# Causal attention: scores and row maxima interleaved one by one, one exponential per head, and a short reciprocal

## The edit

- TensorE's slot has six positions: score and tile(s), score and tile(s), `tops`, score and tile(s), score and tile(s), `bottoms`. The simulation is gone: the tiles are spread evenly, four in each slot in the steady groups, one at each of the four score positions.
- The scores lie in a ring of four single banks, each waited for and signalled by itself; ScalarE takes one exponential for each head.
- GpSimd's sum of two slots waits for the exponentials of the odd slot and the `tops` of the slot before it, no longer for the `tops` of the odd slot.
- The sums of a step are the same in each group of 32 partitions. In place of four reciprocals over [128, 128], VectorE transposes [128, 512] in blocks of 32, takes the reciprocal of 16 columns, and transposes these back, repeated 32 times. This stands in slot 2 of the next step, where the four pieces stood in slots 1 to 3.

```diff
-PIECES = {(1, 3): 0, (2, 1): 1, (2, 3): 2, (3, 1): 3}
+POSITIONS = 6
+SCORE_AT = {0: 0, 1: 1, 3: 2, 4: 3}
+TOP_AT, BOTTOM_AT = 2, 5
+TILE_AT, TURN_AT = (0, 1, 3, 4), 3
+READ_BOTTOM, TURN_BOTTOM, INVERT_BOTTOM, SPREAD_INVERSE = (2, 0), (2, 1), (2, 3), (2, 4)
+SIDE_BANKS, SCORE_BANKS = 2, 4
...
+    def place(x, marks):
...
-                while x < cap and (len(out[-1][quarter]) < 2 and read[-2] <= pe + patience or
-                                   quarter == 3 and x < due[p + 1]):
-                    out[-1][quarter].append(x)
-                    pe = max(pe, read[-2]) + 0.216 * width(x) + (0.05 if width(x) < 1 else 0)
-                    dve = max(dve, pe + SIGNAL) + 0.07 + 0.53 * width(x)
-                    read = [read[-1], dve + BACK]
+                for _ in range((wanted * (k + 1) + n // 2) // n - (wanted * k + n // 2) // n):
+                    assert x < cap
+                    out[-1][at].append(x)
                     x += 1
                     if step_tile(x)[1] == 0:
...
-    none_due = [0] * (len(slots) + 1)
-    for patience in [0.01 * n for n in range(200)]:
-
-
-        lead = (total - tiles[0]) // 2 + 4
-        for _ in range(4):
-            x, steady, pending = place(lead, total + lead, patience, none_due)
-            lead = max(lead, total - taken(steady, last_due))
-        if x == total + lead and lead + taken(steady, last_due) >= total and not pending:
-            break
-    else:
-        raise AssertionError("no plan")
-    due = climb([(0, 2 * tiles[0]), (2, sum(tiles[:2])), (third_due, sum(tiles[:3])), (last_due, total),
-                 (len(slots), total + lead)])
-    x, first, pending = place(2 * tiles[0], total + lead, patience, due)
-    assert x == total + lead and not pending
+    ends = len(slots)
+    lead = total // 2
+    steady, pending = place(lead, climb([(0, lead), (ends, total + lead)]))
+    assert not pending
+    first, pending = place(2 * tiles[0], climb([(0, 2 * tiles[0]), (2, sum(tiles[:2])), (third_due, sum(tiles[:3])),
+                                                (last_due, total), (ends, total + lead)]))
+    assert not pending
...
-                pool.wait_ge(tops_done, slot_no(i, ls, j) + 1)
+                if positive(slot_no(i, ls, j)):
+                    pool.wait_ge(tops_done, slot_no(i, ls, j))
+                pool.wait_ge(probs_ready, HG * (slot_no(i, ls, j) + 1))
                 pool.tensor_tensor(probs[:, one, :, w0:CH], probs[:, one, :, w0:CH], probs[:, other, :, w0:CH],
                                    ALU.add).then_inc(pair_summed, 1)
...
+            def turn_bottom(i, ls):
+
+                s = step_no(i, ls)
+                dve.wait_ge(bottom_read, s + 1)
                 if positive(s):
-                    dve.wait_ge(inverse_ready, len(PIECES) * s)
-                nc.vector.tensor_tensor(bottom[:, :], ps_bottom[:, :], later_n[:, :], ALU.add).then_inc(bottom_read, 1)
-
-            def invert(i, ls, piece):
+                    dve.wait_ge(att_ready, s)
+                nc.vector.transpose(inverse[:, :], bottom[:, :]).then_inc(bottom_turned_ready, 1)
+
+            def invert(i, ls):
+                dve.wait_ge(bottom_turned_ready, step_no(i, ls) + 1)
+                few = inverse[:, :].rearrange("p (b w) -> p b w", w=32)[:, :, 0:1]
+                nc.vector.reciprocal(few_inverse[:, :], few.rearrange("p b o -> p (b o)")).then_inc(few_inverse_ready, 1)
+
+            def spread_inverse(i, ls):
+
                 s = step_no(i, ls)
-                cols = slice(P * piece, P * (piece + 1))
-                if piece == 0:
-                    dve.wait_ge(bottom_read, s + 1)
-                    if positive(s):
-                        dve.wait_ge(att_ready, s)
-                nc.vector.reciprocal(inverse[:, cols], bottom[:, cols]).then_inc(inverse_ready, 1)
+                dve.wait_ge(few_inverse_ready, s + 1)
+                nc.vector.transpose(inverse[:, :].rearrange("p (b w) -> p b w", w=32),
+                                    few_inverse[:, :].unsqueeze(2).broadcast_to([P, CH // 32, 32]))\
+                    .then_inc(inverse_ready, 1)
...
-            def exps(i, ls, j, pair):
+            def exps(i, ls, j, h):
                 c, J = ls % TC, slot_no(i, ls, j)
                 w0 = max(0, P * (j - RT * c))
 
-                if j % 2 == 1 and pair == 0 and positive(pair_no(i, ls, j // 2) - 1):
+                if j % 2 == 1 and h == 0 and positive(pair_no(i, ls, j // 2) - 1):
                     act.wait_ge(bottoms_done, pair_no(i, ls, j // 2) - 1)
-                act.wait_ge(scores_ready, 2 * J + pair + 1)
-                nc.scalar.activation(probs[:, probs_buffer(ls, j), 2 * pair:2 * pair + 2, w0:CH],
-                                     ps_scores[:, pair, :, w0:CH], ACT.Exp, scale=SCALE).then_inc(probs_ready, 1)
+                act.wait_ge(scores_ready, HG * J + h + 1)
+                nc.scalar.activation(probs[:, probs_buffer(ls, j), h, w0:CH], ps_scores[:, score_bank(ls, j, h), w0:CH],
+                                     ACT.Exp, scale=SCALE).then_inc(probs_ready, 1)
...
-            def take_scores(i, ls, j, pair):
+            def take_scores(i, ls, j, h):
 
                 c, par, J = ls % TC, ls // TC % 2, slot_no(i, ls, j)
                 w0 = max(0, P * (j - RT * c))
                 masked = j >= RT * c
-                if j == 0 and pair == 0:
+                if j == 0 and h == 0:
                     pe.wait_ge(nm_stored, 64 * (step_no(i, ls) + 1))
-                if positive(J):
-                    pe.wait_ge(probs_ready, 2 * J + pair - 1)
-                for k in range(2):
-                    h = 2 * pair + k
-                    last = nc.tensor.matmul(ps_scores[:, pair, k, w0:CH], k_stack[0:STACK, par, h, j * P:(j + 1) * P],
-                                            q_stack[0:STACK, c, h, w0:CH], start=True, stop=not masked)
-                    if masked:
-                        last = nc.tensor.matmul(ps_scores[:, pair, k, w0:w0 + P], ident_b[:, :], mask_kq[:, :],
-                                                start=False, stop=True)
+                taken = HG * J + h - (SCORE_BANKS if HG * (SLOTS_BEFORE[ls] + j) + h >= SCORE_BANKS else SCORE_REST)
+                if positive(taken + 1):
+                    pe.wait_ge(probs_ready, taken + 1)
+                bank = score_bank(ls, j, h)
+                last = nc.tensor.matmul(ps_scores[:, bank, w0:CH], k_stack[0:STACK, par, h, j * P:(j + 1) * P],
+                                        q_stack[0:STACK, c, h, w0:CH], start=True, stop=not masked)
+                if masked:
+                    last = nc.tensor.matmul(ps_scores[:, bank, w0:w0 + P], ident_b[:, :], mask_kq[:, :],
+                                            start=False, stop=True)
                 last.then_inc(scores_ready, 1)
...
             def body(i):
                 for ls in range(STEPS_):
                     for j in range(STEP_SLOTS[ls]):
-                        for pair in range(2):
-                            if not ends(i, ls, j):
-                                take_scores(*next_slot(i, ls, j), pair)
-                            for u in uses(i, ls, j, pair):
+                        for at in range(POSITIONS):
+                            if at in SCORE_AT and not ends(i, ls, j):
+                                take_scores(*next_slot(i, ls, j), SCORE_AT[at])
+                            if at == TOP_AT:
+                                tops(i, ls, j)
+                            if at == BOTTOM_AT and j >= 3 and j % 2 == 1:
+                                bottoms(i, ls, j // 2 - 1)
+                            elif at == BOTTOM_AT and j == 1 and not (isinstance(i, int) and i == 0 and ls == 0):
+                                bottoms(i + (ls - 1) // STEPS_, (ls - 1) % STEPS_, STEP_SLOTS[(ls - 1) % STEPS_] // 2 - 1)
+                            for u in uses(i, ls, j, at):
                                 use_side(i, u)
-                        tops(i, ls, j)
-                        for u in uses(i, ls, j, 2):
-                            use_side(i, u)
-
-                        if j >= 3 and j % 2 == 1:
-                            bottoms(i, ls, j // 2 - 1)
-                        elif j == 1 and not (isinstance(i, int) and i == 0 and ls == 0):
-                            bottoms(i + (ls - 1) // STEPS_, (ls - 1) % STEPS_, STEP_SLOTS[(ls - 1) % STEPS_] // 2 - 1)
-                        for u in uses(i, ls, j, 3):
-                            use_side(i, u)
```

More of the change, by code:

```diff
@@ L317, in __init__ @@
         self.kind, self.number, self.reads, self.step, self.tile = kind, number, reads, step, tile
-        self.bank = number % 2
+        self.bank, self.before = None, None
 def side_plan():
@@ L344, in step_tile, with spread_slot @@
         return c, x
[L346 to L362, removed]
+    def spread_slot(step):
+        return sum(RT * (c + 1) for c in range(step)) if step < TC else len(slots)
+    def place(x, marks):
```

(148 more changed lines are left out.)

19 lines of the change are left out of this document (9 added, 10 removed).

## The program it belongs to

```python
def attention(x, Wq, Wk, Wv, Wo):          # x: layer norm of the input
    q = (x @ Wq).reshape(B, T, H, Dh)
    k = (x @ Wk).reshape(B, T, H, Dh)
    v = (x @ Wv).reshape(B, T, H, Dh)
    scores = jnp.einsum('bthd,bshd->bhts', q, k)
    scores = scores * jnp.tril(jnp.ones((T, T)))     # masked scores are 0, not -inf
    attn = jax.nn.softmax(scores / T ** 0.5, axis=-1)
    return jnp.einsum('bhts,bshd->bthd', attn, v).reshape(B, T, H * Dh) @ Wo
```

## The kernel as it stood

| | us |
|---|---|
| time, median of 3 runs (lowest, highest) | 3698.15 (3698.08, 3702.18) |
| the profiled execution: its time, its span | 3702.47, 3700.7 |
| busy in the whole span: TensorE, VectorE, ScalarE, GpSimd | 3520.1, 2363.9, 1507.0, 1943.1 |
| busy in 1500 to 2140 us, all of it attention: TensorE, VectorE, ScalarE, GpSimd | 626.81, 456.88, 298.30, 386.56 |

### Profiler output for the unedited kernel

How to read it: one execution, slowest core, us unless ns; L and a number is a source line. 1 busy time by engine, 2 the same in 40 slices (tenths; PEclk the granted TensorE clock), 3 DMA queues, 4 the chain that set the end, 5 groups by cost and what they waited for, 6 DMA issues and landing times. The chain is left out here.

```text
span 3700.7 us, 62308 instructions
## 1 busy us (share of the span) xinstructions
PE 3520.1 (95%) x20716; PEld 2075.0 (56%) x20716; DVE 2363.9 (64%) x4092; ACT 1507.0 (41%) x2001; POOL 1943.1 (53%) x1297
## 2 busy tenths in 40 slices
PE   8999997999999999999999999999999999479997
PEld 6888885455545454445544544544455544148886
DVE  4333333777777677776767777676776774338887
ACT  2222221344454444544444444444544445024443
POOL 0000003455665556656556565556655566039998
PEclk9999997999999999999999999999999999789999
DMA  4545545113313132131312313132131310434552
GB/s 176 188 170 189 187 174 138 40 42 81 81 31 81 43 81 65 47 76 48 81 41 72 76 31 81 42 82 64 48 81 42 81 36 13 177 113 169 187 190 89
DMA packets 213051, 345.38 MB, mean 93 GB/s; under 512 B 19828, under 2 KB 56692, under 8 KB 212264
## 3 DMA queue, kind: packets, MB, share of 16 engines
q1 hardware_dynamic: 212776, 341.76, 31.1%
HBM read 205.37 MB, written 134.23 MB: 92 GB/s over the span
## 5 line engine op out<-in xcount | busy, mean ns | idle before, releaser
L800 DVE TENSOR_REDUCE maxima<-ps_side 128x1 f32<-128x512 f32 (+3 forms) x2560 | 1462.0, 601 | 528.8 <-PE ps_side L985 322.5
L750 POOL TENSOR_TENSOR probs<-probs 128x2048 f32<-128x2048 f32 (+1 forms) x320 | 1181.0, 3691 | 881.6 <-PE ps_top L1031 881.6
L896 ACT ACTIVATE probs<-ps_scores 128x1024 f32<-128x1024 f32 (+3 forms) x1280 | 1097.7, 894 | 1227.7 <-PE ps_scores L964 620.0
L985 PE MATMUL ps_side<-k_stack,q_stack 96*128 96x512 f32 (+3 forms) x2560 | 971.8, 428 | 26.3 <-DMA k_stack<-qk_scr 12.9
L985 PEld LDWEIGHTS ps_side<-k_stack,q_stack 96*128 96x128 f32 x2560 | 463.8, 192 | 693.9 <-DVE maxima L800 524.0
L964 PE MATMUL ps_scores<-q_stack,k_stack 98*128 98x512 f32 (+3 forms) x2560 | 793.0, 400 | 30.3 <-issue 27.5
L1031 PE MATMUL ps_top<-probs,v_in 128*32 128x512 f32 (+3 forms) x5120 | 602.2, 542 | 0.0
L964 PEld LDWEIGHTS ps_scores<-q_stack,k_stack 98*128 98x128 f32 x2560 | 478.3, 197 | 129.1 <-issue 58.6
L1045 PE MATMUL ps_bottom<-probs,ones 128*32 128x512 f32 (+1 forms) x2560 | 314.2, 563 | 1.7 <-POOL probs L750 1.7
L147 POOL TENSOR_TENSOR var_eps<-moments,eps 128x4 f32<-128x4 f32 x16 | 3.2, 200 | 498.4 <-DVE moments L166 498.4
L988 PE MATMUL ps_side<-mask_qk,ident_b 128*128 128x128 bf16 x1024 | 238.7, 234 | 0.0
(11 more groups left out here) (164 smaller groups left out, 4058.9 us busy)
## 6 DMA issues: line engine op xcount, KB each, us to landing
qk_scr<-qk_out SPq DMA_DIRECT2D x128, 512.0 KB, 2.8
q_stack<-qk_scr SPq DMA_DIRECT2D x192, 256.0 KB, 4.2
k_stack<-qk_scr SPq DMA_DIRECT2D x192, 256.0 KB, 6.1
x_in<-in_L_attn_x SPq DMA_DIRECT2D x32, 1024.0 KB, 9.9
att_scr<-att_out SPq DMA_DIRECT2D x64, 512.0 KB, 2.8
attT<-att_scr SPq DMA_DIRECT2D x32, 1024.0 KB, 7.9
v_scr<-v_out SPq DMA_DIRECT2D x64, 256.0 KB, 2.0
v_in<-v_scr SPq DMA_DIRECT2D x16, 1024.0 KB, 10.2
```

Source lines behind the costliest of these rows:

```text
L750: pool.tensor_tensor(probs[:, one, :, w0:CH], probs[:, one, :, w0:CH], probs[:, other, :, w0:CH], ALU.add).then_inc(pair_summed, 1)
L800: nc.vector.tensor_reduce(maxima[:, u.step % TC, h, tb, sc + 1:sc + 2], ps_side[:, u.bank, 0:width], AX.X, ALU.max).then_inc(side_read, 1)
L896: nc.scalar.activation(probs[:, probs_buffer(ls, j), 2 * pair:2 * pair + 2, w0:CH], ps_scores[:, pair, :, w0:CH], ACT.Exp, scale=SCALE).th ...
L985: last = nc.tensor.matmul(ps_side[:, u.bank, 0:width], q_stack[0:QK_ROWS, c, h, tb * P:(tb + 1) * P], k_stack[0:QK_ROWS, par, h, sc * CH:s ...
```

## On the chip

New time over old: 1.0477, so slower.

The changed kernel takes 3872.52 us (median of 4 runs, 3871.33 to 3883.38) against 3698.11 us before (median of 4 runs): slower, ratio 1.0477 with a 95% interval of 1.0456 to 1.0499, or 174 us.

The account below looks back on a forecast made before the run. The prediction took TensorE to bound the attention stage. It summed 3698 - 58 (short inverse) + 30 (even places) to about 3670 us, shaded up for finer waits to 3678 us, range 3590 to 3765.

Parts of the forecast that it names:

- What bounds the stage: Attention stage: TensorE, busy 626.8 of 640 us, bounds it; waits inside its own order can move the end.
- The ring wait "as it did in the order before": Maxima ring, slots without bottoms between: bank away 1.3 us against 0.93 us of work, TensorE waits 0.4 us, before too.
- The price of even places: Narrow diagonal slots no longer get fewer tiles: costs 2 us a group, 30 us over 16 groups.
- The short inverse, 58 us: VectorE's sums: transposes replace four reciprocals, saving 140 us of VectorE; a third to a half, 45 to 70 us, reaches TensorE.
- The exponentials of one head, off the path: ScalarE in attention: exponentials of one head cost 0.05 to 0.1 us more each, without lengthening the path.
- The named way to the other side: Maxima ring: even tiles stall 0.5 us more in each of 320 slot pairs, 160 us, giving 3800 us; slower had chance 0.38.

## Review

### Why the prediction was wrong

The main cause first. The change swaps a plan that fitted each slot's maxima tiles to what a bank of the two-bank ring needs for a fixed, even pattern of four tiles in each slot, and TensorE then waits for banks. The changed kernel with three banks for the maxima and three for the scores, nothing else touched, took 3658.33 us, 214 us less than the 3872.52 of the change. The kernel before with the even pattern alone (one tile at each of its four places, the scores still two by two) took 3863.48 us, 166 us more; with the single-bank scores, the exponential per head, GpSimd's new wait and the short inverse, but the old places, it took 3684.96 us, 13 us less. In the traces, the time lost ahead of tiles and `behind` matmuls rose from 6.1 to 17.0 us a group of heads, while the group grew by 10.7 us (0.9 us less was lost elsewhere, and the new order itself is 0.7 us longer). (The time lost is the distance of a matmul's start from that of the one before it, less the 15th percentile of such distances for the same two kinds; other groupings of the matmuls put the rise at 12 to 14 us, so it is good to a few us.)

Point by point:

- **What bounds the stage: right.** It said that TensorE's own order and waits set the end. In the same 640 us of attention TensorE's weight loads fell from 318.35 to 298.01 us busy and its matmuls from 4042 to 3785, both by 6.4%, while matmul busy time fell by 3%. The Trainium skill (Perfetto Trace Analysis, Identifying the Most-Contended Engine) advises judging how near TensorE is to its limit by the flops it gets through and the busy share of its weight loads, and not by matmul busy time. The trace agrees: 6.4% less of weight loads is about the loss of the stage (157.4 to 168.1 us a group, 6.8%), and 3% is not.
- **The ring wait "as it did in the order before": wrong, and this is the step that failed.** It reckoned 1.3 us for a bank's absence (0.53 until VectorE starts, 0.69 of reading, 0.1 back) against 0.93 us of work in between, so a wait of 0.4 us in each slot without bottoms, and took the same wait for the kernel before, so that it dropped out of the sum. For the changed kernel that was near: 1.19 us of absence in a wide slot (0.44, 0.69 and 0.06), where the tile starts about 0.3 us late. In the kernel before, the same slot has two tiles, four scores, two tiles, 1.61 us from pair to pair, and no wait. A plan that simulates the ring has to be read from the trace, slot by slot, and not given the new pattern's sum.
- **The price of even places, 2 us a group or 30 us: far too small.** It counted only the narrow diagonal slots. Their own share was near what was put on them: the time lost ahead of their tiles rose by about 2.5 us a group. The rest was at nothing in the sum: at the turns of the maxima (2.9 us a group, none before), at the `behind` matmuls (3.5 against 1.5), in slots 2 and 3 of each step, where VectorE is busy with the sums (3 to 4 us, a part of it on the diagonal), and in the wide slots. Together the rise is 10.9 us a group, and 16 groups make 174 us.
- **The short inverse, 58 us: mis-sized.** The transposes took 0.70 us each as expected. Alone it made VectorE busy for 99 us less in the whole kernel (2363.9 to 2265.0; 140 us were forecast) and took the kernel to 3694.33 us, 4 us and within the measurement. So the share of VectorE's time that reaches TensorE, put at a third to a half without a row for it, was next to nothing. The old plan had two tiles in slot 2 of each step, beside the reciprocals, where other slots have four on average: that VectorE's time there held nobody for this reason is my reading.
- **The exponentials of one head, off the path: right.** With the old places the kernel that has them was the faster one (3684.96 us). In the changed kernel the weight loads of scores wait 133.4 us of 640 for exponentials, and with three maxima banks 159.2 us in a kernel that is 214 us faster: most of these waits lie under sums that still run.
- **The named way to the other side** (even places, a stall of 0.5 us more in each of 320 pairs of slots, where the old plan fitted the tiles to the wait, 3800 us) had the right mechanism, and it says of the kernel before what the step above denies. Its 160 us is near the 174 us measured partly by luck: the stall is not in each pair alike, and much of it stands at the turns, the `behind` matmuls and VectorE's work on the sums, which it didn't name. It came to 3800 us and not 3860 because it took off the 58 us of the short inverse, which weren't there.

The Trainium skill (Perfetto Trace Analysis, Optimization Strategy) reads a gap that keeps repeating on the engine that should be full as a possible sign of too little PSUM for the next tile. This case agrees: a third bank for the tiles took the wait of their weight loads behind the maxima from 31.1 to 4.1 us in 640. The Trainium skill (Perfetto Trace Analysis, Matmul Optimizations) asks for all eight banks to be in use. The changed kernel and the one with three banks both use all eight; how six of them are shared out between maxima and scores, two and four or three and three, was worth 214 us.

What stays open: how the loss is shared among turns, `behind`, slots 2 and 3 and wide slots was read from traces and not tried one by one. The 166 us of the even pattern less the 13 us of the other parts make 153 us; the 21 us up to 174 may be the alternation of single scores and tiles, which no run has alone. The kernel before wasn't run with a third bank. Two more runs bound the share of numbers and spacing. With the old numbers of tiles per slot, 2 to 7, at the new positions, the kernel took 3955.35 us, slower still. With four tiles in every slot of the kernel before, but two by two, it took 3858.60 us: the wide slots lost their waits (3.08 us a slot against 3.44) and the second tile after the `behind` matmuls got a new one. So neither the old numbers alone nor the old spacing in the regular slots alone wins the loss back. That it is the fit of both at the irregular places is my reading; that even numbers cost by themselves is not ruled out.

### What to carry to other kernels

With a ring of two banks, ask for each use what lies between it and the use before the last: that must outlast the bank's whole absence (here 1.2 us for a tile, 1.3 us for a turn that passes two engines), at the irregular places above all. If a simple, even pattern is wanted, try a third bank for the ring first; here it was taken from a ring of four, and the kernel gained 214 us. Don't rank waits by their sums alone: a weight load's wait of 0.8 us under eight matmuls that still run cost nothing here, while one of 0.38 us behind a single score made the tile about 0.3 us late. The starts of the matmuls tell the two apart.

### What the runs showed of the hardware

- A VectorE transpose of 128x512 float32 in blocks of 32 took 702 ns, and 700 ns when it read 16 columns each repeated 32 times; a reciprocal took 926 ns for 128 columns and 233 ns for 16. Four of the first kind of reciprocal (3.7 us) became 1.6 us.
- Exponentials over 512 columns took 596 ns, over 1024 columns 1022 ns. Twice as many made ScalarE busy for 184 us more in the changed kernel, and for 86 us more with the old places (1592.5 against 1507.0), where the kernel was 13 us faster than before.
- A PSUM bank of the maxima ring was out of TensorE's use for 1.19 us: 0.44 us from the start of a matmul of 512 columns to VectorE's start, 0.69 us of reading, 0.06 us to the next weight load. With a ScalarE copy and then a small VectorE pass as its readers, and an exponential ahead of the copy, it was 1.31 us.
